# Attention and mixture-of-experts layer on 8 cores: routing weights widened by VectorE and turned between the down products, logits and silu table reordered, start cleaned in one pass

**Trace summary.** One profiled execution on the slowest core, in us unless ns is written; L12 is line 12 of the kernel. 1 busy time (PEld: TensorE's weight loads), 2 busy tenths in 40 slices (PEclk: granted clock), 3 DMA queues, 4 the chain that ended last, 5 costly groups with the idle time before them and its releaser, 6 DMA issues.

```text
span 145.1 us, 4218 instructions; the slowest of 8 cores (144.6 to 145.1 us)
## 1 busy us (share of the span) xinstructions
PE 133.7 (92%) x1748; PEld 88.4 (61%) x1748; DVE 87.7 (60%) x294; ACT 79.2 (55%) x133; POOL 10.7 (7%) x24
## 2 busy tenths in 40 slices
PE   5999998998999989999999999999989897989980
PEld 5985666765767756756666556575544345566640
DVE  1564882899364981689872068677248879855010
ACT  4005959359776679667567648665534848610010
POOL 7204000000000210000310000011000011000000
PEclk9999999999999999999999999999999999999998
DMA  4799999999999999999999100059999999700000
GB/s 107 202 298 318 299 349 304 334 317 328 329 322 309 347 312 327 322 307 314 294 318 304 61 5 2 5 125 325 268 269 324 350 319 315 311 15 7 0 5 27
DMA packets 7455, 34.07 MB, mean 235 GB/s; under 512 B 878, under 2 KB 3350, under 8 KB 5766
## 3 DMA queue, kind: packets, MB, share of 16 engines
q1 hardware_dynamic: 7142, 33.45, 73.2%
q10 hardware_dynamic: 288, 0.28, 0.8%
HBM read 33.67 MB, written 0.06 MB: 233 GB/s over the span
## 4 chain that ended last, share of the span: by engine, by line
PE 76%; DVE 11%; ACT 6%; issue 3%; POOL 1%; POOLq 0%; ACTq 0%; DVEq 0%
PE PS L975 14%; PE PS L894 12%; PE PS L883 10%; PE PS L911 9%; PE PS L1184 7%; PE PS L929 6%; PE PS L987 4%; PE PS L938 2%; PE PS L1014 2%; PE PS L1034 2%; ACT p_sb L417 2%; PE PS L982 1%; PE PS L960 1%; PE PS L1173 1%; DVE rden L657 1%
## 5 line engine op out<-in xcount | busy, mean ns | idle before, releaser
L417 ACT ACTIVATE p_sb<-PS,sc_bias,sc_scale 125x896 f32<-125x896 f32 (+1 forms) x24 | 26.3, 1096 | 17.9 <-PE PS L911 17.9
L642 DVE TENSOR_SCALAR p_sb<-p_sb 125x896 f32<-125x896 f32 (+1 forms) x24 | 15.0, 624 | 24.5 <-ACT p_sb L417 24.4
L894 PE MATMUL PS<-wv_raw,ctx_tail 128*125 128x256 f32 (+1 forms) x96 | 25.2, 396 | 0.0
L975 PE MATMUL PS<-w_slots,ownT 128*64 128x384 f32 x112 | 20.5, 496 | 0.8 <-ACT room_q L455 0.5
L883 PE MATMUL PS<-ctx_tail,wk_raw 128*128 128x376 f32 x56 | 20.6, 491 | 0.0
L894 PEld LDWEIGHTS PS<-wv_raw,ctx_tail 128*125 128x125 f32 (+1 forms) x96 | 16.7, 187 | 4.0 <-ACT k_sb L398 0.6
L911 PE MATMUL PS<-q_bd,k_sb 32*125 32x112 f32 (+1 forms) x384 | 16.9, 290 | 1.3 <-ACT k_sb L398 1.1
L929 PEld LDWEIGHTS PS<-p_sb,room_v 125*32 125x32 f32 (+1 forms) x768 | 10.9, 109 | 9.9 <-issue 8.1
L392 ACT ACTIVATE room_h<-room_h 128x1124 f32<-128x1124 f32 x14 | 15.9, 1137 | 0.0
L314 POOL TENSOR_TENSOR rstd<-var_eps,neg_half 112x1 f32<-112x1 f32 (+1 forms) x10 | 7.2, 722 | 109.7 <-DVE var_eps L606 109.7
L911 PEld LDWEIGHTS PS<-q_bd,k_sb 32*125 32x125 f32 (+1 forms) x384 | 12.7, 183 | 3.9 <-ACT k_sb L398 1.4
(11 more groups left out here) (148 smaller groups left out, 150.8 us busy)
## 6 DMA issues: line engine op xcount, KB each, us to landing
w_slots<-in_wgu SPq DMA_DIRECT2D x7, 1536.0 KB, 12.4
room_h<-in_ctx SPq DMA_DIRECT2D x8, 1124.0 KB, 10.6
w_slots<-in_wd SPq DMA_DIRECT2D x4, 1536.0 KB, 17.3
ctx_tail<-in_ctx SPq DMA_DIRECT2D x7, 376.0 KB, 8.5
room_h<-in_wgu SPq DMA_DIRECT2D x1, 1536.0 KB, 7.9
pack<-in_pack SPq DMA_DIRECT2D x1, 1168.5 KB, 17.1
ctx_tail<-in_ctx SPq DMA_DIRECT2D x2, 188.0 KB, 6.2
x_sb<-in_x SPq DMA_DIRECT2D x1, 336.0 KB, 7.3
```

The costliest lines, as they stand in the source:

```text
L417: nc.scalar.activation(p_sb[0:r, n % 2].rearrange("p (g x) -> p g x", g=NG4), PS[0:r, S_BANK:S_BANK + GR, 0:KH * PAIR], ACT.Exp, bias=sc_b ...
L642: nc.vector.tensor_scalar(p, p, EXP_MIN, EXP_MAX, ALU.max, ALU.min).then_inc(s.p_ready, 1)
L894: ins = mm(PS[0:rows[c], K_BANK[half], c % 2 * H:(c % 2 + 1) * H], ctx_tail[:, w % TAILS, k, keys], wv_raw[:, k], start=(k == 0), stop=(k ...
L975: ins = mm(PS[half * OWN:(half + 1) * OWN, JOB_BANKS[j][u], 0:JW], ownT[:, k], weights[:, half, u, k], start=(k == 0), stop=(k == KH - 1))
```

**Starting point.**

- median of three executions: 147.93 us
- profiled execution: 147.7 us, span of the slowest core 145.1 us
- cores: 144.6 to 145.1 us, granted clock 0.994 to 1.0
- TensorE busy: 133.7 us, 92%
- VectorE busy: 87.7 us, 60%
- ScalarE busy: 79.2 us, 55%
- TensorE's share of the chain that ended last: 76%
- first window's context halves (2 transfers of 188 KB): issued at 1.65 and 2.60 us, median 6.2 us to landing
- first key weights (2 transfers of 128 KB): median 5.4 us to landing

**Reference program.**

```python
x = x + xattn(layernorm(x), ctx, mask)        # x (8, 56, 256), ctx (8, 1500, 256)
h_in = layernorm(x).reshape(-1, 256)
scores = sigmoid(h_in @ gate_w)               # 64 experts in 8 groups
ids = top 6 of scores + bias within the best 4 groups
w = 2.5 * scores[ids] / sum(scores[ids])
pos = place of the token in the list of its expert
h = silu(h_in @ w_gate[e]) * (h_in @ w_up[e]) # 96 wide
y = sum over chosen e with pos < CAP of w[e] * (h[e] @ w_down[e])
x = x + y + shared expert
```

**Modification.** At the start four filler matmuls between the queries and the first keys are taken out, and cleaning the normalised tokens is one VectorE instruction instead of two. In the last window ScalarE loads the silu table after chunk 1 instead of after the window. Behind the windows the logits of the last tiles go ahead of the turn of job 2, ScalarE saves the turned tokens first, and the three stages of the routing run on VectorE without a job's product between them. The comparison with the capacity, which multiplied by the routing weight, wrote 56x32 elements twice; it now writes each weight 32 times side by side, 56x256 elements, two for each pair of jobs, into `w_rep`. TensorE turned 32-column broadcasts of a weight, 64 of them; it now turns 128x128 blocks, eight of them. Down products begin after the first pair's turn; the other turns of weights, and those of hidden jobs 4 and 7, lie between down products.

```diff
-TURN_BANKS = (6, 4, 5, 4, 5, 6, 2, 0)
-TURN_ORDER = (0, 1, 2, 5, 3, 4, 6, 7)
-HIDDEN_ORDER = {0: 1, 1: 1, 2: 1, 5: 2, 6: 3, 3: 4, 4: 4, 7: 5}
-WT_BANKS = (6, 7, 1, 3)
+TURN_BANKS = (6, 4, 5, 4, 2, 6, 3, 0)
+TURN_ORDER = (0, 1, 2, 5, 3, 6, 4, 7)
+HIDDEN_ORDER = {0: 1, 1: 1, 2: 2, 5: 3, 3: 4, 6: 5, 7: 6, 4: 7}
+WEIGHED_ORDER = (1, 2, 3, 3, 4, 4, 5, 5)
+WT_BANKS = (6, 4, 6, 1)
...
+        room_k = sb("room_k", [128, max(2 * KH * CW, JOBS * 128)])
+        k_sb = room_k[:, 0:2 * KH * CW].rearrange("p (b j t) -> p b j t", b=2, j=KH)
+        w_rep = room_k[:, 0:JOBS * 128].rearrange("p (g e f) -> p g e f", g=JOBS, e=GE)
...
+                        if c == 1:
+                            nc.scalar.activation(warm[:], ident[0:1, 0:1], ACT.Silu)
+                            silu_early(slice(0, FIRST))
...
-                silu_early(slice(0, FIRST))
                 nc.scalar.activation(sh_gu[:, 0], sh_gu[:, 0], ACT.Silu).then_inc(s.silu_ready, 1)
                 silu_early(slice(FIRST, EARLY))
                 silu_late(5)
                 silu_late(6)
                 nc.scalar.activation(warm[:], ident[0:1, 0:1], ACT.Exp)
-                for j in range(FIRST - 1):
+                tokens_turned(NT - 1)
+                for j in range(FIRST):
                     hidden_turned(j)
-                tokens_turned(NT - 1)
-                hidden_turned(2)
-                hidden_turned(5)
                 exp_logits(NT - 1)
                 nc.scalar.activation(warm[:], ident[0:1, 0:1], ACT.Silu)
                 silu_late(7)
-                for j in (3, 4, 6, 7):
+                for j in TURN_ORDER[FIRST:]:
...
                     dst, src = xh[:, i0:i1], xn[:, i0:i1]
-                    step(nc.vector.tensor_scalar(dst, src, 0.0, None, ALU.min))
-                    nc.vector.scalar_tensor_tensor(out=dst, in0=src, scalar=0.0, in1=dst, op0=ALU.max, op1=ALU.add
+                    nc.vector.scalar_tensor_tensor(out=dst, in0=src, scalar=0.0, in1=src, op0=ALU.min, op1=ALU.max
...
                 dve.wait_ge(s.silu_ready, 1)
-                hidden_early(slice(0, FIRST))
+                hidden_early(slice(0, 2))
+                dve.wait_ge(s.silu_ready, 2)
+                hidden_shared()
                 token_raw(last)
                 token_delta(last)
                 token_moments(last)
+                hidden_early(slice(2, 3))
                 token_first(last)
                 hidden_late(5)
+                dve.wait_ge(s.silu_ready, 3)
+                hidden_early(slice(3, 4))
+                for stage in range(3):
+                    route(last, stage)
                 hidden_late(6)
-                dve.wait_ge(s.silu_ready, 3)
-                hidden_early(slice(FIRST, EARLY))
-                hidden_shared()
-                route(last, 0)
-                route(last, 1)
+                dve.wait_ge(s.pos_psum, 1)
+
+                def repeat_weights(i):
+                    for half in range(2):
+                        experts = slice(half * E // 2 + 2 * GE * i, half * E // 2 + 2 * GE * (i + 1))
+
+                        def repeated(a):
+                            return a.unsqueeze(2).to_broadcast([S, 2 * GE, FS])
+
+                        nc.vector.scalar_tensor_tensor(
+                            out=w_rep[half * OWN:half * OWN + S, 2 * i:2 * i + 2].rearrange("p g e f -> p (g e) f"),
+                            in0=repeated(PS[0:S, M_BANK, experts]), scalar=CAP - 0.5, in1=repeated(wtok[:, experts]),
+                            op0=ALU.is_lt, op1=ALU.mult).then_inc(s.weights_ready, 1)
+
+                repeat_weights(0)
                 hidden_late(7)
-                route(last, 2)
-                dve.wait_ge(s.pos_psum, 1)
-                for half in range(2):
-                    experts = slice(half * E // 2, (half + 1) * E // 2)
-                    nc.vector.scalar_tensor_tensor(out=w_halves[half * OWN:half * OWN + S], in0=PS[0:S, M_BANK, experts], scalar=CAP - 0.5,
-                                                   in1=wtok[:, experts], op0=ALU.is_lt, op1=ALU.mult).then_inc(s.weights_ready, 1)
-                for i in range(JOBS // 2):
+
+                def weigh_hidden(jobs):
+                    i, at = jobs.start // 2, jobs.start % 2 * 128
                     dve.wait_ge(s.wT_psum, i + 1)
-                    dve.wait_ge(s.hT_saved, max(TURN_ORDER.index(2 * i), TURN_ORDER.index(2 * i + 1)) + 1)
-                    nc.vector.tensor_tensor(
-                        hT[:, 2 * i:2 * i + 2], hT[:, 2 * i:2 * i + 2],
-                        PS[:, WT_BANKS[i], 0:256].rearrange("p (g t) -> p g t", g=2).unsqueeze(2).to_broadcast([128, 2, SUB, 128]),
-                        ALU.mult).then_inc(s.hw_ready, 1)
+                    dve.wait_ge(s.hT_saved, max(TURN_ORDER.index(j) for j in range(jobs.start, jobs.stop)) + 1)
+                    size = jobs.stop - jobs.start
+                    factors = PS[:, WT_BANKS[i], at:at + size * 128].rearrange("p (g t) -> p g t", g=size)
+                    nc.vector.tensor_tensor(hT[:, jobs], hT[:, jobs], factors.unsqueeze(2).to_broadcast([128, size, SUB, 128]),
+                                            ALU.mult).then_inc(s.hw_ready, 1)
+
+                weigh_hidden(slice(0, 1))
+                weigh_hidden(slice(1, 2))
+                repeat_weights(1)
+                hidden_early(slice(4, 5))
+                for i in range(1, JOBS // 2):
+                    weigh_hidden(slice(2 * i, 2 * i + 2))
+                    if i + 1 < JOBS // 2:
+                        repeat_weights(i + 1)
...
                     ins.then_inc(q_psum, 1)
-                    stay_awake(4, S_BANK)
...
                     turn_hidden(j)
                 turn_tokens(last)
-                turn_hidden(2)
-                pe.wait_ge(s.hT_saved, 1)
-                turn_hidden(5)
                 pe.wait_ge(s.xnT_ready, NT)
                 logits(last)
+                turn_hidden(2)
+                pe.wait_ge(s.h_ready, HIDDEN_ORDER[5])
                 gate_up(7, 0)
                 gate_up(7, 1)
-                pe.wait_ge(s.hT_saved, 3)
-                turn_hidden(3)
-                turn_hidden(4)
-                turn_hidden(6)
-                bank_next(s.weights_ready, 2)
+                bank_next(s.weights_ready, JOBS)
 
                 def positions(ts):
                     for t in ts:
@@ -1160,29 +1176,48 @@
                     return ins
 
                 positions(range(last))
-                turn_hidden(7)
+                pe.wait_ge(s.hT_saved, 1)
+                turn_hidden(5)
+                pe.wait_ge(s.hT_saved, 2)
+                turn_hidden(3)
                 pe.wait_ge(s.sh_ready, 1)
-                pe.wait_ge(s.hT_saved, 6)
+                pe.wait_ge(s.hT_saved, 3)
                 mm(PS[0:OWN, DOWN_BANK, 0:H], sh_gu[:, 0], sd_sb, start=True, stop=False, skip_group_check=True)
                 positions((last,)).then_inc(s.pos_psum, 1)
-                pe.wait_ge(s.weights_ready, 2)
-                for i in range(JOBS // 2):
+                turn_hidden(6)
+
+                def turn_weights(i):
+                    pe.wait_ge(s.weights_ready, 2 * (i + 1))
                     for g in range(2):
-                        for e in range(GE):
-                            expert = (2 * i + g) * GE + e
-                            ins = mm(PS[e * FS:(e + 1) * FS, WT_BANKS[i], g * 128:(g + 1) * 128],
-                                     w_halves[:, expert:expert + 1].to_broadcast([128, FS]), ident[:], start=True, stop=True)
+                        ins = turn(PS[:, WT_BANKS[i], g * 128:(g + 1) * 128], w_rep[:, 2 * i + g].rearrange("p e f -> p (e f)"), ident[:])
                     ins.then_inc(s.wT_psum, 1)
-                for j in range(JOBS):
+
+                def down(j):
                     if j % WD_JOBS == 0:
                         piece_loaded(pe, s, JOBS + j // WD_JOBS)
-                        pe.wait_ge(s.hw_ready, j // 2 + 1)
+                    pe.wait_ge(s.hw_ready, WEIGHED_ORDER[j])
                     weights = down_weights(j)
                     for i in range(SUB):
                         for half in range(2):
                             rows_out = slice(half * OWN, (half + 1) * OWN)
                             ins = mm(PS[rows_out, DOWN_BANK, 0:H], hT[:, j, i, rows_out], weights[:, i, half],
                                      start=(half == 1 and j == 0 and i == 0), stop=(j == JOBS - 1 and i == SUB - 1), skip_group_check=True)
+                    return ins
+
+                pe.wait_ge(s.hT_saved, TURN_ORDER.index(5) + 1)
+                turn_weights(0)
+                down(0)
+                pe.wait_ge(s.hT_saved, TURN_ORDER.index(3) + 1)
+                turn_weights(1)
+                down(1)
+                turn_hidden(4)
+                turn_hidden(7)
+                turn_weights(2)
+                down(2)
+                down(3)
+                turn_weights(3)
```

(8 more changed lines are left out.)

**Predicted.** The prediction took TensorE to bound both places of the change, a serial chain at the start and routing then down products at the end. It summed 147.93 - 1.0 + 0.2 = 147.1 us, range 146.2 to 148.0.

**Outcome.** Slower: a run takes 13.4% more time than it did.

The changed kernel takes 168.1 us (median of four executions, 166.92 to 168.12) where the kernel before takes 147.9 us: a ratio of 1.134 (95% interval 1.128 to 1.140), 20.2 us slower. The forecast was 147.1 us.

The account below looks back on a forecast made before the run.

Parts of the forecast that it names:

- The step that failed: At the start, the fillers stand alone on the chain between queries and keys for 0.91 us, which goes.
- such a shift travels to the end: TensorE is over 90% busy in the middle, so 1.0 us of the start's 1.2 us should reach the end.
- a gain of 1.0 us: At the start, removing the fillers and one cleaning pass was counted as 1.0 us off the kernel's time.
- cleaning stands on the chain: At the start, one of two cleaning passes ahead of the fillers costs 0.29 us, which goes.
- The end: Routing of the last batch and down products: +1.5 - 0.95 us, half of it uncertain, taken as +0.2 us.
- The first down product: At the end, logits ahead of turns and routing without a product inside let it begin about 1.4 us sooner.
- the turns among the down products: Two hidden turns (0.75 us) and three weight turns (0.75 us) now stand inside the 10.54 us of down products.
- The rival that was named: Early keys wait for context transfers, start gives only 0.2 us; down products wait 0.8 us for VectorE; 148.5 us; slower: 0.11.

**Why the prediction was wrong.**

**The main cause.** The four filler products between query and key projection were removed. With them gone alone the kernel before took 165.9 us against 147.9; with them put back alone the changed kernel took 150.6 us against 168.1. So they make 17.5 to 18.0 of the 20.2 us. The granted clock of all eight cores goes from 1.00 to 0.81 near 12 us, 3.6 to 4.5 us after the first keys begin, and does not come back to 1.00. Products that the change does not touch show the price: the mean of a value projection product went from 396 to 453 ns, a factor of 1.14, in a kernel whose chain is TensorE's by three quarters and whose time grew by 1.13.

**The step that failed** is the first one. It said that the fillers stand alone on the chain between queries and keys for 0.91 us, and that taking them out brings the rest forward by that much. As a reading of the chain it was right: the keys began 0.65 us sooner in the trace of the slowest core and waited for no transfer. That such a shift travels to the end was right too: with ten fillers ahead of the queries and none behind, the keys began 0.8 us later and the time was 0.7 us longer. What was wrong is the silent assumption that every other duration stays, a term put at nothing. All durations came from a trace at a clock of 1.00, and the change acted on what had kept it there; TensorE's busy time was 133.7 us before and 154.8 us after. The forecast was 147.1 us; the runs show some 18 us for this one line.

**What in the fillers mattered.** Not that TensorE worked: with a pause of 0.93 us in their place nine of ten executions of the kernel before kept the clock (median 148.5 us). Not their number: moved behind the keys they left 167.3 us. In all these kernels what went with the clock is how late the keys began. The mean start of the first keys over the cores, in the profiled executions, was 8.16 us in the changed kernel (fell), 8.25 us in the kernel before without fillers (fell), 8.38 us with the fillers behind the keys (fell), 9.02 us with the one-pass cleaning alone, 9.09 us in the kernel before and 9.14 us in the changed kernel with its fillers back (kept), 9.65 us with the pause (kept), 9.87 us with ten fillers ahead of the queries (kept).

Two things do not fit a rule of the start alone. With six fillers ahead of the queries and none behind, cores fell in five of seven executions; the keys began at 9.12 us in a profiled one that fell and at 8.86 us in a profiled one that kept the clock. And single cores overlap: a core of the kernel before began its keys at 8.77 us and kept the clock, and so did a core of the kernel without fillers, which fell. So at the edge something else counts too, perhaps the lull between queries and keys; that is not shown, with chips and chance in play. Why a difference of 0.8 us decides, and what on the chip measures it, no run here shows; how far the cores start apart from each other cannot be read from the traces.

The Trainium skill, "TensorE: Matmul & The Clock Gate", Part 1 on the clock gate, describes a peak-current limiter that takes a die to 13/16 of the clock once three of its cores run dense matmuls. This trace agrees on the size, 0.81. It disagrees on the condition: in the trace of the kernel before TensorE was busy for 96% of the time from 15 to 140 us on all eight cores, at 1.00 throughout, and 46 of 48 executions of that kernel kept the clock. By the page's rule the kernel before would itself be at 0.81; the measurement decides.

**The start, point by point.** The one-pass cleaning was priced as part of a gain of 1.0 us. Alone it gave 147.95 against 147.91 us. The reading that cleaning stands on the chain was wrong for the slowest core: there the turn began at 6.12 us with two passes and with one, as it stood behind the ten start-up fillers, and the tokens were clean at 6.01 and 5.69 us.

**The end.** It was forecast at +0.2 us. At full clock it cost +0.9 us, read from the changed kernel with the fillers put back, on a core whose clock stayed at 1.00, against the slowest core before. The first down product came 1.39 us sooner, as forecast (1.4). The terms that were mis-sized are those behind it: the turns among the down products cost 1.77 us (1.5 forecast), and the 96 products, 10.54 us in one stream, took 11.06 us in pieces. On three of eight cores the waits for the pick, the comparison and the first weighed job, TensorE being busy for only 1.04 us of 2 on the slowest, were followed by a clock of 0.50 for some 3 us. That made the down products and turns of these cores 1.4 to 1.6 us longer, and the slowest core sets the time. The addition behind the last product began some 1.0 us later than before on the five other cores and 2.7 us later on the slowest, which is how 2.6 us stand above the kernel before with the fillers back. In the changed kernel as it is, the same fall shows as 0.50 at 146 us.

**The rival that was named** (keys waiting for their context, 148.5 us) did not occur, and it was of the wrong kind: another wait, where the loss was in every product.

**What to carry to other kernels.**

Before taking out a filler, a pause or a wait ahead of dense matmuls on all cores, ask what the granted clock owes to it; price such a change as two outcomes, one per clock, and not as the filler's own length. A flat clock row is a reading of this kernel's order of work, not a constant. When untouched groups of matmuls change their mean, look at the clock before looking at the diff. When two kernels' spans are compared, look first at what ends each of them.

**What the runs showed of the hardware.**

- A third level of the granted clock, 0.81, was entered at 11.7 to 14.1 us and not left for 1.00 again in the profiled executions; in one of them it fell further, to 0.50 for some 3 us in the down products, and came back to 0.81.
- It came by neighbouring pairs of cores: in one execution of the changed kernel cores 2 to 5 ran at 0.82 and had spans of 165.1 to 166.6 us, while cores 0, 1, 6 and 7 ran at 0.98 to 0.99 and had spans of 145.6 to 148.1 us. In one execution of the kernel before cores 0 and 1 had 0.82, cores 2 and 3 had 0.86 and the other four 0.99 to 1.0, so a pair need not be at 0.81 for the whole kernel.
- Taking out 0.9 us of light products cost 18 us.
- At the end of the kernel, the same stretch of half-idle TensorE was followed by a clock of 0.50 on three cores and by 1.00 on five.
- In three kernels (the changed one, the same with its fillers back, and the one with the pause) ScalarE ended up to 1.5 us after all other engines, on every core, and the time was only some 1.6 us above the longest span; in the kernel before it was 2.6 us. What delays ScalarE there is not shown.
